# Reading three steps ahead instead of one in two scatter passes of a graph network

### What is the reference?

```python
h_in = h + vn[batch]
edge_emb = edge_attr @ conv_edge_w[l] + conv_edge_b[l]      # 16 -> 128 features
msg = relu(h_in[src] + edge_emb)
agg = segment_sum(msg, dst, num_segments=N)
z = relu((h_in + agg) @ conv_w1[l] + conv_b1[l]) @ conv_w2[l] + conv_b2[l]
...
h = z + h_in
```

### What was edited?

In passes 1 and 2 everything ahead of the scatter is done three steps ahead instead of one: the projection, the added rows and the ReLU, in four PSUM banks instead of two, and the one-hots. Pass 0 keeps one step. VectorE loads its registers for a step in the body of that step. At the end of a pass the steps past the last one (one before, three after) are computed on padding, as before, and waited for.

```diff
+        TERMS_AHEAD = [1, 3, 3]
...
-                S = GIN[l]
+                S, lead = GIN[l], TERMS_AHEAD[l]
...
-                    act.activation(rows[u], bank(2 + u % 2), ACT.Relu).then_inc(S["rectified"], 1)
+                    act.activation(rows[u], bank(2 + u % (lead + 1)), ACT.Relu).then_inc(S["rectified"], 1)
...
-                    rectify(s + 1, (u + 1) % RING)
+                    rectify(s + lead, (u + lead) % RING)
...
-                rectify(0, 0)
+                for s in range(lead):
+                    rectify(s, s)
                 walk(act, body, rounds=13)
...
-                    if not (isinstance(s, int) and s < 2):
-                        pe.wait_ge(S["rectified"], s - 1)
-                    pe.matmul(bank(2 + u % 2), ea1[u % 4][:, :], W["L2_conv_edge"][:, l * CH * D:(l + 1) * CH * D],
+                    held(pe, S["rectified"], s - lead)
+                    pe.matmul(bank(2 + u % (lead + 1)), ea1[u % 4][:, :], W["L2_conv_edge"][:, l * CH * D:(l + 1) * CH * D],
                               start=True, stop=False)
...
-                    pe.matmul(bank(2 + u % 2), ident[:, :], Gall[:, bass.ds(at, CH * D)], start=False,
+                    pe.matmul(bank(2 + u % (lead + 1)), ident[:, :], Gall[:, bass.ds(at, CH * D)], start=False,
                               stop=True).then_inc(S["projected"], 1)
...
-                project(0, 0)
-                add_rows(0, 0)
...
+                for s in range(lead):
+                    project(s, s)
+                    add_rows(s, s)
...
-                    load_steps(s + 1, (u + 1) % RING)
-                    project(s + 1, (u + 1) % RING)
+                    load_steps(s + lead, (u + lead) % RING)
+                    project(s + lead, (u + lead) % RING)
                     pe.wait_ge(S["onehot"], s + 1)
                     pe.wait_ge(S["rectified"], s + 1)
                     scatter(s, u, S).then_inc(S["scattered"], 1)
-                    add_rows(s + 1, (u + 1) % RING)
+                    add_rows(s + lead, (u + lead) % RING)
...
-                load_steps(0, 0)
-                one_hot(0, 0, S)
...
+                for s in range(lead):
+                    one_hot(s, s, S)
...
-                    load_steps(s + 1, (u + 1) % RING)
-                    one_hot(s + 1, (u + 1) % RING, S)
+                    load_steps(s, u)
+                    one_hot(s + lead, (u + lead) % RING, S)
                     add_sums(s, u, S)
...
-                dve.wait_ge(S["rectified"], STEPS + 1)
+                dve.wait_ge(S["rectified"], STEPS + lead)
```

More of the change, by code:

```diff
@@ L670, in _, with rectify @@
                 out_of_psum(f"gin {l} rows out", hr)
-                S = GIN[l]
+                S, lead = GIN[l], TERMS_AHEAD[l]
                 begin(act, f"gin {l} edges")
-                def rectify(s, u, S=S):
+                def rectify(s, u, S=S, lead=lead):
                     act.wait_ge(S["projected"], s + 1)
                     held(act, S["scattered"], s - RING + 1)
-                    act.activation(rows[u], bank(2 + u % 2), ACT.Relu).then_inc(S["rectified"], 1)
+                    act.activation(rows[u], bank(2 + u % (lead + 1)), ACT.Relu).then_inc(S["rectified"], 1)
                 def copy_turned(s, u):
@@ L682, in copy_turned, with body @@
                     act.copy(turned16[u % 2], bank(4 + u % 2)).then_inc(onehots_copied, 1)
-                def body(s, u, rectify=rectify, copies=l == 0):
-                    rectify(s + 1, (u + 1) % RING)
+                def body(s, u, rectify=rectify, copies=l == 0, lead=lead):
+                    rectify(s + lead, (u + lead) % RING)
                     if copies and on(s - 1):
                         copy_turned(s - 1, u - 1)
-                rectify(0, 0)
+                for s in range(lead):
+                    rectify(s, s)
                 walk(act, body, rounds=13)
@@ L903, in load_steps, with project, add_rows @@
                                     step_i[0:1, NSP:3 * NSP].rearrange("p (k s) -> p k s", k=2)[:, :, bass.ds(s, CH)])
-                def project(s, u, S=S, l=l):
+                def project(s, u, S=S, l=l, lead=lead):
                     pe.wait_ge(S["edge_data"][u], rows_landed(s, u, S))
-                    if not (isinstance(s, int) and s < 2):
-                        pe.wait_ge(S["rectified"], s - 1)
-                    pe.matmul(bank(2 + u % 2), ea1[u % 4][:, :], W["L2_conv_edge"][:, l * CH * D:(l + 1) * CH * D],
+                    held(pe, S["rectified"], s - lead)
+                    pe.matmul(bank(2 + u % (lead + 1)), ea1[u % 4][:, :], W["L2_conv_edge"][:, l * CH * D:(l + 1) * CH * D],
                               start=True, stop=False)
-                def add_rows(s, u, S=S):
+                def add_rows(s, u, S=S, lead=lead):
                     at = pe.snap(slot_of[u], min_val=0, max_val=(RING - 1) * CH * D)
@@ L917, in add_rows, with body @@
                     pe.wait_ge(S["landed"], pe.snap(need, min_val=1, max_val=GROUPS) + S["passes before"] * GROUPS)
-                    pe.matmul(bank(2 + u % 2), ident[:, :], Gall[:, bass.ds(at, CH * D)], start=False,
+                    pe.matmul(bank(2 + u % (lead + 1)), ident[:, :], Gall[:, bass.ds(at, CH * D)], start=False,
                               stop=True).then_inc(S["projected"], 1)
                 load_steps(0, 0)
-                project(0, 0)
-                add_rows(0, 0)
-                def body(s, u, S=S, load_steps=load_steps, project=project, add_rows=add_rows, turns=l == 0):
-                    load_steps(s + 1, (u + 1) % RING)
-                    project(s + 1, (u + 1) % RING)
+                for s in range(lead):
+                    project(s, s)
+                    add_rows(s, s)
+                def body(s, u, S=S, load_steps=load_steps, project=project, add_rows=add_rows, turns=l == 0, lead=lead):
+                    load_steps(s + lead, (u + lead) % RING)
+                    project(s + lead, (u + lead) % RING)
                     pe.wait_ge(S["onehot"], s + 1)
@@ L1271, in _, with body @@
                     link(dve.tensor_tensor(vsum[:, :], vsum[:, :], vn[:, :], ALU.add))
-                load_steps(0, 0)
-                one_hot(0, 0, S)
-                def body(s, u, S=S):
-                    load_steps(s + 1, (u + 1) % RING)
-                    one_hot(s + 1, (u + 1) % RING, S)
+                for s in range(lead):
+                    one_hot(s, s, S)
+                def body(s, u, S=S, lead=lead):
+                    load_steps(s, u)
+                    one_hot(s + lead, (u + lead) % RING, S)
                     add_sums(s, u, S)
                 walk(dve, body, rounds=13)
-                dve.wait_ge(S["rectified"], STEPS + 1)
+                dve.wait_ge(S["rectified"], STEPS + lead)
                 if l == 0:
```

### What did one profiled run look like?

The page is one execution under the profiler, slowest core; times in us unless marked ns, Lnnn a source line. Parts: engine busy times, 40 slices in busy tenths (PEclk is TensorE's granted clock), DMA queues, the critical chain, the costliest instruction groups (busy, mean ns, idle before and its releaser), DMA issues.

```text
span 8815.1 us, 178067 instructions
## 1 busy us (share of the span) xinstructions
PE 7339.9 (83%) x45872; PEld 5010.8 (57%) x46010; DVE 5120.3 (58%) x15112; ACT 3059.9 (35%) x10374; POOL 4929.4 (56%) x5412
## 2 busy tenths in 40 slices
PE   4998887988677877888777888989978989799996
PEld 2444443987445544444444446777757777677775
DVE  5888886012112221122211228899989999889898
ACT  1000001301222221111111116667766767655564
POOL 0001111000777767777677766777747777477774
PEclk9999998999999988788888888999989999899998
DMA  1000011964333322222222223333323333233332
GB/s 46 8 22 30 37 45 61 357 238 149 85 86 89 92 73 59 59 60 60 55 59 60 60 54 83 91 92 91 89 70 92 94 90 90 70 90 92 89 91 61
DMA packets 501741, 731.64 MB, mean 83 GB/s; under 512 B 128746, under 2 KB 406593, under 8 KB 485012
## 3 DMA queue, kind: packets, MB, share of 16 engines
q1 hardware_dynamic: 350484, 414.14, 14.2%
q0 software_dynamic: 150528, 308.58, 13.2%
HBM read 597.78 MB, written 124.32 MB: 82 GB/s over the span
## 4 chain that ended last, share of the span: by engine, by line
PE 28%; issue 21%; POOL 19%; DVE 17%; DMA 9%; DVEq 2%; POOLq 1%; ACT 1%; ACTq 1%; SPq 0%
POOL rows_and_onehots L543 18%; PE ps L826 14%; DMA rows_and_onehots<-node_table,idx 8%; PE ps L855 4%; DVE w L1377 3%; DVE ps L1388 3%; PE ps L918 2%; PE ps L980 1%; PE ps L800 1%; DVEq L1239 1%; DVE sval L1370 1%; DVE hr L1431 1%; PE ps L991 1%; DVE mnew L1348 1%; PE ps L983 1%
## 5 line engine op out<-in xcount | busy, mean ns | idle before, releaser
L543 POOL DMA_INDIRECT rows_and_onehots<-node_table,idx x4704 | 4623.4, 983 | 1414.3 <-issue 1173.6
L1262 DVE TENSOR_TENSOR agg<-agg,ps 128x128 f32 x660 | 189.5, 287 | 2247.3 <-PE ps L808 2244.4
L918 PE MATMUL ps<-rows_and_onehots,ident 128*128 x1326 | 862.6, 738 | 633.9 <-POOLq L553 631.6
L677 ACT ACTIVATE w<-ps 128x512 f32<-128x512 f32 x663 | 395.8, 597 | 2527.8 <-PE ps L918 2527.8
L808 PEld LDWEIGHTS ps<-rows_and_onehots,w 128*128 128x128 f32 x5280 | 780.9, 218 | 463.0 <-issue 389.0
L991 PE MATMUL ps<-hr,rows_and_onehots 128*128 128x132 f32 (+1 forms) x5280 | 783.4, 292 | 212.4 <-DVE hr L1431 197.4
L980 PE MATMUL ps<-w_L_gnn_We,hr 128*128 128x512 f32 x1344 | 828.0, 701 | 78.1 <-DMA w<-turned_onehots_bf 40.2
L758 ACT ACTIVATE hr<-iota_d,dloc 128x128 f32<-128x128 f32 x2724 | 871.0, 390 | 2.5 <-issue 1.3
L529 POOL TENSOR_TENSOR rows_and_onehots<-rows_and_onehots 128x3210 f32<-128x3210 f32 x25 | 147.1, 5882 | 1256.9 <-ACT rows_and_onehots L639 1256.9
L910 PE MATMUL ps<-w_L_conv_edge,ea 65*128 65x512 f32 x1326 | 819.4, 704 | 35.2 <-DMA ea<-in_ea 26.9
L808 PE MATMUL ps<-rows_and_onehots,w 128*128 128x128 f32 x5280 | 823.1, 306 | 0.0
(11 more groups left out here) (224 smaller groups left out, 11816.2 us busy)
## 6 DMA issues: line engine op xcount, KB each, us to landing
w<-turned_onehots_bf SPq DMA_DIRECT2D x672, 128.0 KB
rows_and_onehots<-node_table,idx POOLq DMA_INDIRECT x4704
hr<-in_ea SPq DMA_DIRECT2D x672, 64.0 KB
w<-adjacency_turned SPq DMA_DIRECT2D x26, 1600.0 KB, 7.2
adjacency<-rows_and_onehots SPq DMA_DIRECT2D x25, 1600.0 KB, 5.2
w<-adjacency SPq DMA_DIRECT2D x25, 1600.0 KB, 11.6
rows_and_onehots<-adjacency_turned SPq DMA_DIRECT2D x24, 1600.0 KB, 7.1
turned_onehots_bf<-w SPq DMA_DIRECT2D x224, 128.0 KB
```

The source lines that it names most:

```text
L543: pool.indirect_dma_start(out=G[q][:, (i % CH) * D:(i % CH + 1) * D], out_offset=None, in_=table[:, :], in_offset=bass.IndirectOffsetOnAxi ...
L677: act.activation(rows[u], bank(2 + u % 2), ACT.Relu).then_inc(S["rectified"], 1)
L918: pe.matmul(bank(2 + u % 2), ident[:, :], Gall[:, bass.ds(at, CH * D)], start=False, stop=True).then_inc(S["projected"], 1)
```

### How long did it take before?

| | |
|---|---|
| median of 3 executions | 8840.65 us (8825.03 to 8850.35) |
| profiled execution: its own time, its span | 8817.02 us, 8815.1 us |
| TensorE matmul busy | 7339.9 us, 83% of the span |
| VectorE busy | 5120.3 us, 58% |
| GpSimd busy | 4929.4 us, 56% |
| ScalarE busy | 3059.9 us, 35% |
| pass 1, 3300 to 3500 us: TensorE, GpSimd busy, granted clock | 155.36 us, 154.35 us, 0.79 |
| pass 2, 4500 to 5000 us: TensorE, GpSimd busy, granted clock | 394.33 us, 385.94 us, 0.83 |

### Did it help?

Change in run time: +0.17%.

| | before | changed |
|---|---|---|
| median | 8840.97 us (32 executions) | 8859.01 us (31 executions) |
| changed to before, 95% interval | | 1.0017 (1.0010 to 1.0023) |
| profiled execution: own time, span | 8817.02 us, 8815.1 us | 8861.52 us, 8859.4 us |

The change makes the kernel slower by 0.17%, that is by some 15 us (9 to 20 us; the two medians lie 18 us apart). The two profiled executions differ by 44 us, more than that; so the two traces are compared stage by stage, not by their spans.

The account below looks back on a forecast made before the run. The prediction took passes 1 and 2 to be bound by GpSimd issuing gathers one after the other; 8840.65 us plus about 11 us for two longer pass ends gave 8852 us, range 8832 to 8870 us.

Parts of the forecast that it names:

- no change: Whole kernel: a time within 0.3% of the kernel before, chance 0.81; faster had 0.05, slower 0.14.
- The gathers set the pace, and the lead can't speed them up: Passes 1 and 2: GpSimd issues gathers one after the other, 0.29 us gaps, never waiting for a slot; no gain.
- TensorE's earlier work only moves its wait: Passes 1 and 2: TensorE idles waiting for gathers to land; projecting earlier moves that wait without shortening it.
- The start of a pass gives nothing back: Start of passes 1 and 2: gathers start as before, the first scatter just comes later; no time gained.
- The end of a pass is longer by two bodies: End of passes 1 and 2: three bodies follow the last added rows instead of one; 5.6 us each, about 11 us.
- TensorE at half clock at the ends, and in the dense products, as the strongest way to a slower end: Pass ends: four bodies of 5.6 us, 23 us, and some 10 us behind them, making 8874 us; slower had chance 0.14.

### Why was the prediction right?

It said 8852 us (8832 to 8870 us), 0.13% more and called no change; measured were 8859 us and a ratio of 1.0017. The range is wide enough to hold the kernel before as well, so the time alone doesn't bear out the reasons; the traces and the runs do. The main cause of the outcome is the longer end of passes 1 and 2, the stretch from a pass's last gather to the next pass's first: 12.2 us more in the two.

**The gathers set the pace, and the lead can't speed them up: right but for 3 us.** Pass 1 had gaps of 0.29 us between gathers before and has the same after, and GpSimd's busy time stayed at 767.7 to 767.9 us a pass. With half of the gathers left out a pass fell from 1040 to 662 us, so the gathers are the limit. That they never wait for a slot, as the prediction said, holds: the eight gaps over 0.4 us in the two passes before stand where GpSimd waits for a landing. With a lead of three they are gone, here and without the padding, which the prediction didn't foresee and whose cause no run shows; from the first to the last gather the two passes became 3.0 us shorter. The bar of 0.95 us per gather is issue, not transfer: with the padding left out, the last gather of pass 1 starts at 4227.29 us, and TensorE, after 2.78 us of waiting for it, adds its rows at 4231.19 us. The Trainium skill says so too, in "Perfetto Trace Analysis", section "DMA Instruction — SWDGE (GPSIMD)": the reported end is where the descriptors are written and not where the data has moved.

**TensorE's earlier work only moves its wait: right.** Its wait on gathers in pass 1 rose from 196.6 to 215.9 us. The prediction said nothing of a shorter body (one step's projection, scatter and added rows); there is one, 2.62 us instead of 2.72 us where TensorE binds, as the scatter no longer stands right behind its ReLU. It's worth 12.9 us in two passes with half of the gathers; with all of them it became waiting.

**The start of a pass gives nothing back: right.** The first sum of pass 1 ended 22.6 us after its first gather instead of 12.4 us, and the gathers went on at their pace.

**The end of a pass is longer by two bodies: right, and the main cause of the outcome.** Where one padding step (a step past the last one, computed on padding and waited for) followed the last added rows, three do, with the scatters that they trail. Predicted were 2 x 2.82 = 5.6 us a pass and 11 us in all. From the last gather to the next pass's first gather the two passes took 6.0 and 6.2 us more; to the last ReLU alone 5.2 and 3.7 us more, since in pass 2 of the kernel before the one body itself took 4.4 us at a lower clock (the last rows are added at 5266.23 us, the padding step's at 5270.60 us), while the bodies of the changed kernel take 2.61 to 2.74 us. Less the 3.0 us of the gathers, the two passes grew by 9.2 us. With the lead put back to one in the same code they fell from 2106.9 to 2098.7 us (2097.7 before), the two ends from 120.5 to 110.0 us (108.3 before), and the kernel to a ratio of 1.0001; with the lead of three kept and only the padding taken away, to 2100.1 us, 108.9 us and 0.9995. Eight further bodies at each end alone cost 43.5 us in the trace, 2.7 us a body on average, in full on the path.

**TensorE at half clock at the ends, and in the dense products, as the strongest way to a slower end: not seen.** The three bodies of the changed kernel ran at full clock (1.02 us for a pair of products). Behind them, from the last ReLU to the next pass's first gather, the two passes took 37.6 and 57.5 us instead of 36.8 and 55.0 us, at a granted clock of 0.85 in both instead of 0.92 and 0.84: 3.2 us, not the 10 us feared, and one profile of each kernel doesn't put even these down to the change.

**Left over.** 15 us were timed (9 to 20 us), of which passes 1 and 2 explain 9.2 us in the traces. The rest lies within the interval or in the attention passes that follow, whose code is the same, and isn't settled. The kernel before itself had medians of 8841, 8852 and 8846 us in its three sets of executions, so times of different sets are compared only by their ratios to it.

### What carries over to other kernels?

Before a stage is run further ahead, look whether the engine that sets the pace ever waits for it: here GpSimd's gaps were 0.3 us on average, whoever was named as the releaser, and depth elsewhere became waiting, but for 3 us of some 2000. Depth has a price that doesn't show in the steady state: each step of lead adds a padding step, and a scatter held back, to the end of every pass, where it stands on the path: 12.2 us for two steps in two passes here. Write the last steps out instead of padding them, which took all but 0.5 us of it away. Where an effect is smaller than the spread between executions, count it between two marks in the trace, such as the last gather of a pass and the first of the next, and let the timed ratio only confirm it.

### What did the runs show of the hardware?

The granted clock went with how TensorE was fed, in kernels with a lead of one: with all gathers, TensorE waiting between bodies, passes 1 and 2 ran at a mean of 0.83 and 0.82; with half of them, TensorE busy 495.3 of 500 us, at 0.98. A pair of products took 2.07 us right behind a wait of 2.78 us and 1.02 us in an unbroken run, the two levels of 1.2 and 2.4 GHz. It needn't be the first pair: with the lead put back to one, the pair behind a wait of 3.28 us took 1.17 us, and the next one, the projection behind it, 1.97 us. So the body of 2.6 us in a tight row is no measure of the body in the waiting stretch.

GpSimd issued the gathers of a pass back to back, 0.95 us each with gaps of 0.29 us on average: 784 of them in 992 to 994 us, in the kernel before and the changed one.

The attention passes, in unchanged code, took 3488 to 3532 us in the profiles of kernels with equal work there, at granted clocks of 0.91 to 0.93.
